# Scattering expert rows while computing, a third score bank in two attention stages, and a reordered local attention

**Profiler page.** The page is one execution under the profiler, slowest core; times in us unless marked ns, Lnnn a source line. Parts: engine busy times, 40 slices in busy tenths (PEclk is TensorE's granted clock), DMA queues, the critical chain, the costliest instruction groups (busy, mean ns, idle before and its releaser), DMA issues. The chain is left out here.

```text
span 9702.4 us, 109745 instructions
## 1 busy us (share of the span) xinstructions
PE 6747.6 (70%) x36480; PEld 3514.7 (36%) x36480; DVE 4783.5 (49%) x7251; ACT 3123.7 (32%) x6809; POOL 2120.6 (22%) x2322
## 2 busy tenths in 40 slices
PE   5766755667756577655546999877677666677777
PEld 4666541411244112211112444434344333344343
DVE  4555424246423465477774444444444555444444
ACT  2111123235412255133331122344344333344343
POOL 1222120221132311034431100033142000033231
PEclk7788776768878688777778687988888777788888
DMA  0000010122111110000000322111110000011110
GB/s 28 0 0 0 19 44 21 44 66 61 47 45 54 41 35 24 11 0 0 0 0 13 63 49 45 34 39 33 32 36 21 7 0 0 16 36 31 36 36 25
DMA packets 249853, 264.30 MB, mean 27 GB/s; under 512 B 111392, under 2 KB 178848, under 8 KB 247520
## 3 DMA queue, kind: packets, MB, share of 16 engines
q1 hardware_dynamic: 241248, 242.23, 9.5%
q0 software_dynamic: 8192, 16.79, 0.6%
HBM read 122.56 MB, written 69.21 MB: 20 GB/s over the span
## 5 line engine op out<-in xcount | busy, mean ns | idle before, releaser
L1781 ACT ACTIVATE s_l3l_probs<-ps,s_l3l_biases,s_l3l_q_inverse 128x128 f32<-128x128 f32 x1024 | 454.8, 454 | 630.5 <-DVE s_l3l_biases L1846 630.5
L2005 PE MATMUL ps<-s_l2b_hc,ident 128*128 128x512 f32 x512 | 355.2, 832 | 407.8 <-DVE s_l2b_hc L2097 407.6
L1972 POOL TENSOR_TENSOR s_l2b_Bx<-s_l2b_du,s_l2b_B 128x512 f32<-128x512 f32 x256 | 415.2, 1645 | 620.4 <-DVE s_l2b_du L2085 375.2
L2092 DVE TENSOR_TENSOR_SCAN s_l2b_state<-s_l2b_decay,s_l2b_Bx 128x512 f32<-128x512 f32 x256 | 430.6, 1720 | 114.4 <-POOL s_l2b_Bx L1972 114.4
L592 DVE TENSOR_REDUCE s_L1a_negmax<-ps 128x1 f32<-128x512 f32 x512 | 324.8, 684 | 192.5 <-PE ps L460 188.5
L1010 DVE TENSOR_REDUCE s_L3a_negmax<-ps 128x1 f32<-128x128 f32 (+3 forms) x512 | 236.1, 488 | 349.6 <-PE ps L846 346.9
L592 DVE TENSOR_REDUCE s_L2a_negmax<-ps 128x1 f32<-128x512 f32 x512 | 324.2, 684 | 151.4 <-PE ps L460 148.5
L1632 POOL TENSOR_TENSOR s_l3l_probs<-s_l3l_probs,s_l3l_inverse 128x512 f32<-128x512 f32 x256 | 265.9, 1039 | 572.1 <-DVE s_l3l_inverse L1851 563.3
L1654 PE MATMUL ps<-s_l3l_hs,s_l3l_wqk 128*128 128x512 f32 x512 | 308.4, 723 | 114.7 <-POOL s_l3l_hs L1600 70.8
L861 PE MATMUL ps<-s_L3a_ks,s_L3a_qs 40*128 40x256 f32 (+3 forms) x1024 | 355.3, 600 | 29.0 <-DVE s_L3a_kvsq L1025 16.5
L988 ACT ACTIVATE s_L3a_pt<-ps 128x256 f32<-128x256 f32 (+3 forms) x512 | 195.4, 434 | 520.5 <-PE ps L846 518.6
(11 more groups left out here) (658 smaller groups left out, 16214.4 us busy)
## 6 DMA issues: line engine op xcount, KB each, us to landing
s_l3l_qk<-s_l3l_rope SPq DMA_DIRECT2D x1024, 64.0 KB, 2.0
scratch_rope<-s_L3a_rope SPq DMA_DIRECT2D x32, 512.0 KB, 2.8
s_L3a_qs<-scratch_rope SPq DMA_DIRECT2D x64, 128.0 KB
s_L3a_ks<-scratch_rope SPq DMA_DIRECT2D x64, 128.0 KB
s_L0e_slots<-scratch_sent SPq DMA_DIRECT2D x16, 384.0 KB, 5.7
scratch_done<-s_L0e_back SPq DMA_DIRECT2D x48, 128.0 KB, 1.7
scratch_square<-s_L1a_rows SPq DMA_DIRECT2D x24, 256.0 KB
scratch_parts<-s_L1a_split SPq DMA_DIRECT2D x16, 384.0 KB
```

What stands on the lines that cost most here:

```text
L1781: act.activation(t["probs"][:, U % (LAG + 1), k, :], ps[:, U % 2, P * k:P * (k + 1)], ACT.Exp, bias=t["biases"][:, U % (LAG + 1), k:k + 1] ...
L1972: pool.tensor_tensor(t["Bx"][:, n % 2, k, :], t["du"][:, k, :], t["B"][:, n % 2, :], ALU.mult).then_inc(s["bx_ready"], 1)
L2005: pe.matmul(ps[:, 4 + k, :], g["ident"][:, :], t["hc"][:, (n - 1) % 2, k, :], start=(n == 1), stop=(n == STATES)).then_inc(s["summed"], 1)
L2092: vec.tensor_tensor_scan(t["state"][:, k, :], t["decay"][:, n % 2, k, :], t["Bx"][:, n % 2, k, :], 0.0, ALU.mult, ALU.add).then_inc(s["sca ...
```

**Old kernel.**

| what | before |
|---|---|
| median of three runs | 9698.33 us |
| the profiled execution | 9704.18 us, span 9702.4 us |
| PE (TensorE matmul) | 6747.6 us busy, 70% |
| DVE (VectorE) | 4783.5 us, 49% |
| ACT (ScalarE) | 3123.7 us, 32% |
| POOL (GpSimd) | 2120.6 us, 22% |
| granted TensorE clock, mean | 0.798 |
| DMA | 264.30 MB, mean 27 GB/s |

**Task.**

```python
# experts (layers 0 and 1, twice each): every token goes to its best of 8 experts
e = argmax(x_flat @ router_w.T)                  # 4096 tokens
y = act(x_flat @ w1[e] + b1[e]) @ w2[e] + b2[e]  # 128 -> 512 -> 128
# layer 0: times the probability, and tokens beyond an expert's capacity (768) give 0

# attention (layers 1 and 2): 16 heads of 8 features, 512 x 512 scores
out = softmax(q @ k.T * scale) @ v

# local attention (layer 3, two passes of two): 8 heads of 64, windows of 64
q, k = rotary(l2norm(q) * qs), rotary(l2norm(k) * ks)
sim = q_window @ concat(k_previous, k_window).T  # masked to the last 64 keys
out = softmax(sim) @ concat(v_previous, v_window)
x = x + out @ wo
```

**Modification.** The experts' results are scattered straight to token rows, two indirect DMAs a block, as blocks are done; each slot row carries its token number in four more columns, and the destinations are worked out from it. At the end eight plain DMAs bring the rows back. In layer 1's experts the weight copies go from GpSimd to ScalarE. In the paired attention, maxima may also use bank 4 or 5 while its values are not in use, and the values of a step come one step later, behind the next maxima. In local attention the scores come before the transposes, the values lag by three units, the reciprocal stands behind the next unit's maximum, and the preparations are ordered anew.

```diff
 # paired_attention
+                spare = (5,) if 1 < u < 9 else () if u in (1, 9) else (4,)
                 for half in range(2):
                     if b + 1 < BATCH:
-                        yield from pair_of_maxima(b + 1, 2 * u + half)
+                        for item in pair_of_maxima(b + 1, 2 * u + half):
+                            yield item, spare + (6, 7)
...
-    for item in order():
-        bank = bank_of(item)
+    for item, banks in order():
+        bank = min(banks, key=lambda k: turn[k])
+        turn[bank] = len(place) + 1
...
                     for pair in range(2):
                         scores(b, u, pair)
-                        if pair and u:
-                            values(b, u - 1)
                         if b + 1 < BATCH:
                             for item in pair_of_maxima(b + 1, 2 * u + pair):
                                 side(item)
+                    if step:
+                        values(*divmod(step - 1, NH))
                     for item in extras(b, u):
                         side(item)
-                values(b, NH - 1)
 # local_attention, TensorE
-            for U in range(BATCH * UNITS + LAG):
+            for U in range(BATCH * UNITS + BEHIND):
                 b, u = divmod(U, UNITS)
-                if U >= LAG:
-                    turns(U - LAG)
                 if b < BATCH:
                     scores(U)
+                if LAG <= U < BATCH * UNITS + LAG:
+                    turns(U - LAG)
+                if U >= BEHIND:
+                    values(U - BEHIND)
+                if b and b < BATCH and u == BEHIND:
+                    side(("out", b - 1))
+                if b < BATCH:
                     for item in prep(b + 1, u):
                         side(item)
-                if U >= LAG:
-                    values(U - LAG)
...
 # local_attention, VectorE, behind the maximum and the biases of unit U
+                if U:
+                    invert(U - 1)
+                    for item in prep((U - 1) // UNITS + 1, (U - 1) % UNITS):
+                        if item[0] in ("proj", "norm"):
+                            take(item)
                 for item in prep(b + 1, u):
-                    take(item)
-                vec.wait_ge(s["exp_ready"], START + 4 * U + 4)
-                vec.wait_ge(s["probs_ready"], START + max(U - LAG, 0))
-                vec.reciprocal(t["inverse"][:, U % (LAG + 1), :], t["sum"][:, U % (LAG + 1), :]).then_inc(s["inverse_ready"], 1)
+                    if item[0] in ("pick", "qinv"):
+                        take(item)
 # local_attention, GpSimd: rotate(b + 1, u) moves from before the product to behind it
 # sent_experts, GpSimd
-            pool.wait_ge(g["sent"], SENT)
-            pool.wait_ge(s["stored"], START + 16 * BLOCKS)
-            for n in range(TILES):
-                pool.indirect_dma_start(out=t["rows"][:, n, :], out_offset=None, in_=done_d, in_offset=bass.IndirectOffsetOnAxis(ap=fetch_by[:, n:n + 1], axis=0)).then_inc(g[f"fetched{n // 4}"], 16)
+            for j in range(BLOCKS):
+                if j % PER == 0:
+                    pool.wait_ge(s["homes_ready"], START + j // PER + 1)
+                pool.wait_ge(s["back_ready"], START + j + 1)
+                for i in range(2):
+                    pool.indirect_dma_start(out=done_d, out_offset=bass.IndirectOffsetOnAxis(ap=t["home"][:, 2 * j + i:2 * j + i + 1], axis=0), in_=t["back"][:, j, half(i)], in_offset=None).then_inc(g["returned"], 16)
 # sent_experts, SyncE
-            for j in range(BLOCKS):
-                sp.wait_ge(s["back_ready"], START + j + 1)
-                sp.dma_start(done_d[j * BLOCK:(j + 1) * BLOCK].rearrange("(p k) d -> p (k d)", p=P), t["back"][:, j, :]).then_inc(s["stored"], 16)
+            sp.wait_ge(g["returned"], RETURNED)
+            for k in range(BATCH):
+                sp.dma_start(t["done"][:, 4 * k:4 * k + 4, :], done_d[k * T:(k + 1) * T].rearrange("(n p) d -> p n d", p=P)).then_inc(s[f"done{k}"], 16)
 # sent_experts, ScalarE (new; GpSimd did this in layer 1 before)
+            def take_weights(j):
+                owner = act.value_load(t["expert"][0:1, j:j + 1], min_val=0, max_val=EXPERTS - 1)
+                if j >= STAGED:
+                    act.wait_ge(s["down_done"], START + j - STAGED + 1)
+                for k, a in enumerate(("up", "down")):
+                    act.activation(t["taken"][:, j % STAGED, k, :], t[a][:, :, :].rearrange("p e d -> p (e d)")[:, bass.ds(owner * HIDDEN, HIDDEN)], ACT.Copy).then_inc(s["weights_taken"], 1)
```

More of the change, by code:

```diff
@@ L247, in extras @@
             items.append(("turn", b, 1))
[L248 to L252, removed]
+        if u in (2, 3) and b + 2 < BATCH:
+            items += [("part", b + 2, part) for part in range(PARTS) if part // 2 == u - 2]
+        if u == 4 and b:
+            items.append(("sums", b - 1))
+        if u == 5 and b:
+            items.append(("ctx", b - 1))
+        if u == 6 and b + 1 < BATCH:
             items.append(("v", b + 1))
-        if u == 9 and b + 1 < BATCH:
+        if u == 10 and b + 1 < BATCH:
             items.append(("turn", b + 1, 0))
-        if u == 9 and b and l1:
+        if u == 12 and b and l1:
             items.append(("out", b - 1))
@@ L462, in side @@
                     k = item[2]
-                    for r in range(2):
-                        taken(pe, ("max", b, GH * k + GH - 2 + r, KT - 1))
+                    for n in range(GH * k + GH - 2, GH * k + GH):
+                        for qt in range(KT):
+                            taken(pe, ("max", b, n, qt))
                     for qt in range(KT):
@@ L521, in _ @@
                 for u in range(NH):
+                    step = b * NH + u
                     if u % GH == 0:
                         pe.wait_ge(s["max_stacked"], START + (2 * b + u // GH + 1) * 32)
+                    if u in (2, 10):
+                        pe.wait_ge(s["o_copied"], START + 2 * b + u // 10)
                     for pair in range(2):
                         scores(b, u, pair)
-                        if pair and u:
-                            values(b, u - 1)
                         if b + 1 < BATCH:
@@ L530, in _ @@
                                 side(item)
+                    if step:
+                        values(*divmod(step - 1, NH))
                     for item in extras(b, u):
                         side(item)
-                values(b, NH - 1)
+            values(BATCH - 1, NH - 1)
             for item in LAST:
@@ L643, in _ @@
                             add_out(item[1])
+                    if b and u == 0:
+                        copy_second(b - 1)
             copy_second(BATCH - 1)
-            share(BATCH - 1)
+            share_first(BATCH - 1)
+            share_second(BATCH - 1)
             if l1:
@@ L1496 @@
 LAG = 2
+BEHIND = 3
 WINDOW = 64
@@ L1529, in order @@
             for u in range(UNITS):
+                if b and u == BEHIND:
+                    yield ("out", b - 1)
                 yield from prep(b + 1, u)
-                if b and u == LAG:
-                    yield ("out", b - 1)
         yield ("out", BATCH - 1)
@@ L1632, in _ @@
                     own(pool.tensor_tensor(tile, tile, share, ALU.mult), s["probs_ready"], U + 1)
+                    if u < 4 and b + 1 < BATCH:
+                        rotate(b + 1, u)
                     if u == 4 and b + 2 < BATCH:
@@ L1825, in take, with invert @@
                     taken_by(vec.tensor_tensor(h[:, cols], h[:, cols], out, ALU.add), item)
+            def invert(U):
+                vec.wait_ge(s["exp_ready"], START + 4 * U + 4)
+                vec.wait_ge(s["probs_ready"], START + max(U - LAG, 0))
+                vec.reciprocal(t["inverse"][:, U % (LAG + 1), :], t["sum"][:, U % (LAG + 1), :]).then_inc(s["inverse_ready"], 1)
             def copy_pair(q):
@@ L1846, in _ @@
                 vec.tensor_tensor(t["biases"][:, U % (LAG + 1), :], t["negmax"][:, U % (LAG + 1), :], t["q_inverse"][:, b % 2, tiles, c], ALU.mult).then_inc(s["max_ready"], 1)
-                for item in prep(b + 1, u):
-                    take(item)
-                vec.wait_ge(s["exp_ready"], START + 4 * U + 4)
-                vec.wait_ge(s["probs_ready"], START + max(U - LAG, 0))
-                vec.reciprocal(t["inverse"][:, U % (LAG + 1), :], t["sum"][:, U % (LAG + 1), :]).then_inc(s["inverse_ready"], 1)
-                if U > LAG and (U - LAG) % 2:
-                    copy_pair((U - LAG) // 2)
-                if b and u == LAG:
+                if U:
[3 more added lines that the diff above has]
+                            take(item)
+                for item in prep(b + 1, u):
+                    if item[0] in ("pick", "qinv"):
+                        take(item)
+                if U > BEHIND and (U - BEHIND) % 2:
+                    copy_pair((U - BEHIND) // 2)
+                if b and u == BEHIND:
                     take(("out", b - 1))
-            copy_pair(BATCH * PAIRS - 1)
```

(76 more changed lines are left out.)

85 lines of the change are left out of this document (40 added, 45 removed).

**Effect.** Change in run time: -3.0%.

The changed kernel takes 9405.03 us (median of four runs, 9378.13 to 9425.26) against 9698.56 us: a ratio of 0.9699, 95% interval 0.9669 to 0.9729, or about 293 us less. The profiled execution took 9411.23 us, its span is 9409.6 us.

What follows compares the result with a forecast made beforehand. The prediction held that order and buffers, no single engine, bound the kernel. Experts 96, paired attention 157 and local attention 128 us sum to 381 us off 9698, about 9320 us, with a range of 9130 to 9530.

Steps and rivals of the forecast that it cites:

- the experts' term: Four expert stages: scattering each block while the next is computed saves about 4 x 24 = 96 us.
- the attention's: Paired attention, two stages: third bank and values behind the maxima save 0.7 us in 112 steps each, 157 us.
- local attention's: Four local passes, 256 units: maximum before the reciprocal, values lagging three units, about 0.5 us a unit, 128 us.
- The way to a slower time: Expert blocks held up 240 us, local units 0.5 us more, bank gives 80: about 9890 us; slower had chance 0.05.
- 23 were estimated for what is left: Experts, behind the last block: two issues, their landing, eight plain loads and eight groups' scaling, transposing and adding, 23 us.
- The forecast's 47.7 us: Experts before the change: time from the start of the last block's copy to the end of the residual add.
- a step of 4.81 us: Paired attention before the change: step length in the stretch read, with VectorE idle for 2.13 us of it.
- 0.7 were forecast: Paired attention: estimated saving in us per step, in 112 steps of each of two stages.
- a fifth of ScalarE's wait: Local attention: share counted of the 2.46 us a unit waited for biases, as TensorE is also busy; about 0.5 us.

**Why the prediction held its range, and which terms were off.**

The change made the kernel 293 us faster, 9405 us against the 9320 us forecast, in the range of 9130 to 9530 us. Three parts gave about equally, experts 108, paired attention 90 and local attention 112 us by their stages' lengths, and 14 us were lost at the start. That the total came within 85 us of the forecast is partly luck: the experts' term was too small, the attention's too large, the start was missing, and local attention's came out near for a wrong reason. The way to a slower time, 9890 us (blocks held up by 2.5 us each by the scatters and the weight copies), did not come: a stage's 24 blocks take 87 us with the scatters and without. Its sum comes out only with the experts' 96 us counted as won beside it, which it does not say.

- Experts, forecast 96 us, measured 108. The mechanism was right. 32 gathers, 1.25 us apart, stood behind the last block's copy; now two scatters and eight plain loads do. From that copy to the last add of a layer 0 stage 47.4 us became 18.7, where 23 were estimated for what is left; in layer 1, 46.0 became 14.5 and 15.0. (The forecast's 47.7 us, counted as it said, to the end of the last add, is 48.1.) With the experts and the start alone put back as before, the kernel took 9504.73 us, about 100 us more than the changed one.
- The start, not in the sum: SyncE sends 40 DMAs of blanks in place of 12 before the first layer, and TensorE begins at 27.4 us in place of 14.5. The code of the change showed the loops; the cost was left out.
- Paired attention, forecast 157 us for the bank and the later values together, measured 90. Two things failed. The larger is that the values behind the maxima were to help the bank: with the values back in their old place and the bank kept, the two stages take 1157.5 us in place of 1194.0, so the new place costs some 37 us. The bank carries the gain: without it, and with the new place kept, the stages take 1298.5 us, 104.5 more. The other is the size. It was taken from a step of 4.81 us in a stretch with a granted clock of 0.50; where the clock is 1.00 a step took 3.30 us, of which VectorE was idle for 0.82, and takes 2.70 now, 0.60 less where 0.7 were forecast. The change also moved the preparations of these stages to other steps, and no kernel that was tried puts them back: what they add to the 90 us, or take from it, is not shown. In which wait the 37 us lie is open too.
- Local attention, forecast 128 us, measured 112: near by luck, for a wrong reason. The forecast held that the next maximum waits behind the reciprocal, which waits for the exponentials, and counted a fifth of ScalarE's wait because TensorE is busy. But in the kernel before VectorE waited 131.8 us there, and 285.2 us in front of the rotation's products for ScalarE's squares, and 115.2 us for ScalarE's root of the norms. With the late reciprocal, the scores placed first, the values three units behind and the other moved preparations all kept, and the delay of the rotation and the norms alone undone, the passes took 2093.8 us, 62 more than before and 173.5 more than in the changed kernel. There the first seven units of a sequence take 49.4 us, where the kernel before took 52.2 and the changed one 42.4. So 7.0 of the 9.8 us that they won go with the delay: VectorE takes the products and the norms one unit later and no longer waits for the squares (5.4 us in all), and GpSimd rotates behind its product. Which of these three counts was not tried apart. Nor was the clock: in the fifth and sixth unit, which give 4.4 of the 9.8 us, the mean granted clock rose from 0.77 and 0.64 to 1.00.
- What held the gain down was not TensorE's work, as the forecast had it, but a chain that it did not look at. The next sequence's keys go through norms, a reciprocal of 3.35 us and a product, and then 16 DMAs issued 0.63 us apart, and its scores wait for the last of them. Two kernels send the keys without waiting for their norms, so that the scores leave the norms out. In the kernel before, where slower units nearly hid the chain, that took 51 us from the passes; in the changed kernel it took 291 us. Without the chain the change would have given 1981.3 less 1629.3, 352 us; it gave 112. So by these runs some 240 us were won by the units and given back at the changes of sequence. The maxima show it: units 0 to 6 of a sequence fell from 52.2 to 42.4 us, and the step across to the next sequence rose from 5.7 to 12.8 us, 7.1 us at each of 28 changes, about 200 us. The chain had not become shorter with the units: from the square root of the norms to the last issue it took 19.4 us before and 20.1 after. Two places of the change lengthen it, the norms that are taken one unit later (2.5 us) and the two products that now stand together (3.1 us more from the second product to the last issue); with the norms and the rotation back in their own unit the step across still took 12.2 us. How much another order of the chain would give back was not tried. The clock is not behind the 291 us: it was 0.88 in the passes of the changed kernel and 0.95 with the keys sent early, but units 0 to 6 took 42.4 and 42.5 us.

**What to carry to other kernels.**

When a wait on one engine is to be removed inside a pipelined stage, add up the longest chain that feeds the stage's next round (here norm, reciprocal, product and 16 issues of one queue) and compare it with the round's length; in this kernel the gain stopped there. Price a step at each level of the clock that the stage runs at, and weigh the levels by the steps at each. When an edit bundles a buffer and an order, read the effect of each by itself: here taking the buffer away cost 104.5 us and taking the order away gave 37 back.

**What was not expected of the hardware.**

SyncE's queue issued the DMAs of 64 KB 0.63 us apart (13 in 8.19 us), while each landed 2.0 us after its issue:

```profile
s_l3l_qk<-s_l3l_rope SPq DMA_DIRECT2D x1024, 64.0 KB, 2.0
```

So 16 such DMAs in a row cost about 10 us by their issue, more than the landing of the last. Of the landing, the Trainium skill (DMA: Bandwidth & Descriptors, section "Anatomy of one DMA — SWDGE (gpsimd) path") says that a DMA has a fixed cost of about 2 us, most of it until the last byte is confirmed; the 2.0 us here agree in size, on another queue than the one the section fits; what they consist of no run here shows.

An indirect DMA of 128 rows held GpSimd for 0.96 us, and the next followed 1.26 us behind it, in the scatters as in the gathers. 48 of them beside the blocks of a stage cost the blocks nothing that the trace shows (87.1 us for 23 steps in layer 0 with and without them).
